# Attention of a decoder layer: three jobs in flight, and the maxima subtracted on TensorE instead of VectorE

## The chip, the core and the metric

The kernel runs on one core of a Trainium2 chip. The metric is the device time of one execution in microseconds. The kernel before took 458.98 us, the median of three runs (457.58 to 459.45). Engine names are those of the profile: PE is TensorE, DVE is VectorE, ACT is ScalarE, POOL is GpSimd, SP is SyncE, which here only issues DMAs.

## What is computed

Six residual blocks, each followed by a layer norm, on x of shape (8, 128, 128) and a context of 77 rows for each of the 8 batches. Only the first two are touched by the change:

```python
x = _layernorm(x + _L0_attn_ref(x, L0_attn_Wq, L0_attn_Wk, L0_attn_Wv), axis=-1)
x = _layernorm(x + _L0_xattn_ref(x, ctx_1024, ctx_1024, L0_xattn_Wq, L0_xattn_bq, ...), axis=-1)
x = _layernorm(x + _L0_ffn_ref(...), axis=-1)      # routed experts
x = _layernorm(x + _L1_attn_ref(...), axis=-1)     # nearest keys in a window
x = _layernorm(x + _L1_xattn_ref(x, ctx_1024), axis=-1)
x = _layernorm(x + _L1_ffn_ref(...), axis=-1)      # quantised
```

`_L0_attn_ref` is self-attention with 16 heads of 8 (128 queries, 128 keys of the same batch) without biases. `_L0_xattn_ref` is cross-attention with 16 heads of 8 from the result of the first block to the 77 context rows, with biases on q, k and v and an output projection Wo with bias bo.

## The kernel before

The work of the two attention blocks is cut into eight jobs: self-attention and cross-attention of four pairs of batches. Inside a job the two batches are called p = 0 and 1. A job has these steps:

- PE projects x (or, for cross-attention, the transposed result of self-attention, and the context) to keys and queries in float32. They are laid out in 4 groups of 128 rows so that 4 heads can be multiplied beside each other, and each number is split into a bfloat16 high part (ACT, `keep_high`) and the rest (DVE `split_self`, or POOL for cross-attention, whose bias DVE adds first in `add_bias`). Values are projected and split alike (`keep_high_values`, `low_values`).
- `max_scores`: PE multiplies queries by keys once, and `row_maxes` on DVE finds the largest score of each row, four instructions for each p.
- `turn_maxes`: PE transposes these maxima by a multiplication with the identity. `lower_queries`: DVE subtracts them from a spare row of the queries, so that the next product has the maximum already taken off.
- `exp_scores` on PE and `exps_of` on ACT: the scores again, transposed, and their exponentials, four instructions for each p.
- The exponentials are split into a high half (the top 16 bits, read in place) and a low part, for j = 0, 1 by POOL (`low_probs`) and j = 2, 3 by DVE (`split_probs`).
- `weigh`: 64 matmuls of 9 columns for each p sum values and the row total. DVE divides, adds x and finds the layer norm's statistics, POOL takes the power -1/2 (`power`), DVE applies it (`layernorm_apply`). Cross-attention transposes its result and multiplies it by Wo between the division and the sum (`turn`, `output_projection`).

A round works on one self job (s, of pair t + 1) and the cross job of the pair before it (c, of pair t), one set of work buffers for each kind. There is a first round with a self job alone, a hardware loop (`Fori`) of three rounds with both, and a last round with a cross job alone. Within a round every engine runs the steps in an order written by hand, and all engines come to its end before much of the next round can start. PE's round is: keys and queries of s, maxima of s, projections of c, maxima of c, then four units of exponentials and weighing, with the output projection of c between them.

The eight PSUM banks are 0 to 3 for the scores (one for each j), 4 and 5 for the queries, values, turned maxima and weighted sums of self-attention, and 6 and 7 for the same of cross-attention and for the self keys (`OWN`, `SELF_KEYS`). Inputs of each pair are loaded within the loop by SP. After attention the router, the experts and the other blocks follow; the change leaves them as they are.

## Time and profile before

| what | value |
|---|---|
| median of three runs | 458.98 us (457.58 to 459.45) |
| the profiled execution | 457.7 us, of which the span from the first to the last instruction is 455.9 us |
| attention, from the start to the last layer norm | 0 to 178.9 us |
| the three rounds with both kinds | start at 36.83, 75.52 and 113.42 us, the last round at 151.2 us |
| mean granted clock of TensorE | 0.658 of full |

The page names each engine's busy time over the whole span. For this change only the first 178.9 us count, so the views are taken of that stretch or of one round of it. A group's row gives the busy time in all and the mean of one instruction in ns, then the idle time of the engine just before and what ended it.

### The profile page before, as it was taken

The page shows a single profiled execution, that of the slowest core. Times are in us where ns is not written, and L with a number is a line of the kernel's source. Part 1 is how long each engine was busy: PE and PEld are TensorE (multiplying, and loading weights), DVE is VectorE, ACT ScalarE, POOL GpSimd, SP SyncE. Part 2 cuts the span into 40 slices and gives each one's busy share as a digit, 9 for nine tenths or more (in the row PEclk, how much of TensorE's full clock was granted, in tenths as well). Part 3 has the DMA queues.
Part 4 walks back from the last instruction along what each step waited for, and adds up shares of the span by engine and source line. Part 5 has one row for each costly group of instructions (what it writes and reads, how often), then busy time and mean ns, then how long its engine had stood idle before and what let it go on. Part 6 is the DMA issues. An engine that isn't in the chain of part 4 may idle for free.

```text
span 455.9 us, 10401 instructions
## 1 busy us (share of the span) xinstructions
PE 291.5 (64%) x3613; PEld 235.3 (52%) x3613; DVE 320.1 (70%) x1383; ACT 168.7 (37%) x316; POOL 185.9 (41%) x256
## 2 busy tenths in 40 slices
PE   0579599779868658269950576377866786575322
PEld 0458378559646546149850254356754575464001
DVE  0678777886886573875006546999999999636685
ACT  0334352253443331023320257356655564122341
POOL 5041372364344541077750414556655555101001
PEclk9958656755955755569995658666777665565555
DMA  7700000100010000024612000000000000000001
GB/s 282 241 14 12 20 4 13 30 12 12 0 30 0 23 1 24 1 57 143 185 61 93 0 1 3 1 2 2 1 0 0 0 0 1 0 1 0 1 0 46
DMA packets 13616, 15.01 MB, mean 33 GB/s; under 512 B 3663, under 2 KB 10425, under 8 KB 13459
## 3 DMA queue, kind: packets, MB, share of 16 engines
q1 hardware_dynamic: 12563, 12.75, 8.9%
q0 software_dynamic: 1024, 1.89, 1.4%
q8 instruction: 16, 0.26, 0.2%
q14 instruction: 13, 0.11, 0.1%
HBM read 11.18 MB, written 3.67 MB: 33 GB/s over the span
## 4 chain that ended last, share of the span: by engine, by line
DVE 39%; PE 30%; issue 13%; POOL 8%; ACT 4%; DMA 3%; SPq 1%; DVEq 1%; POOLq 0%; ACTq 0%
DVE hT L1757 11%; DVE best L1755 9%; PE bank L680 6%; POOL parts_all L490 5%; PE bank L893 4%; DVE self_max L1394 3%; PE bank L906 3%; PE bank L842 2%; PE bank L938 2%; DMA wa<-pack_a 1%; PE bank L763 1%; PE bank L762 1%; DVE h_max L1865 1%; DVE x_all L1684 1%; PE bank L748 1%
## 5 line engine op out<-in xcount | busy, mean ns | idle before, releaser
L1757 DVE MATCH_REPLACE8 hT<-best,hT 128x96 f32<-128x96 f32 x192 | 44.0, 241 | 0.0
L490 POOL TENSOR_TENSOR parts_all<-probs_odd 128x512 bf16<-128x512 f32 (+1 forms) x16 | 20.0, 1269 | 44.6 <-ACT probs_odd L1146 44.6
L1001 PE MATMUL bank<-wa,kept 128*96 128x128 f32 x64 | 13.5, 380 | 34.3 <-DVE kept L1767 34.3
L1755 DVE MAX8 best<-hT 128x8 f32<-128x96 f32 x192 | 32.9, 243 | 0.0
L680 PE MATMUL bank<-xT_in,wa 128*128 128x128 f32 x128 | 24.1, 374 | 10.5 <-DMA wa<-pack_a 10.5
L1146 ACT ACTIVATE probs_odd<-bank 128x512 f32<-128x512 f32 (+1 forms) x32 | 16.4, 596 | 34.2 <-PE bank L734 34.2
L1001 PEld LDWEIGHTS bank<-wa,kept 128*96 128x96 f32 x64 | 10.1, 173 | 36.5 <-DVE kept L1767 36.2
L538 POOL TENSOR_TENSOR rstd<-var,neg_half 128x4 f32<-128x4 f32 x8 | 8.2, 1031 | 50.5 <-DVE var L1678 50.5
L680 PEld LDWEIGHTS bank<-xT_in,wa 128*128 128x128 f32 x128 | 23.4, 287 | 10.5 <-issue 10.5
L1010 PEld LDWEIGHTS bank<-vw,hid 96*32 96x32 f32 x512 | 23.4, 155 | 8.6 <-ACT hid L1266 8.6
L1010 PE MATMUL bank<-vw,hid 96*32 96x17 f32 x512 | 24.3, 216 | 5.6 <-ACT hid L1266 5.6
L524 POOL DMA_INDIRECT uT<-xb_dram,pair x16 | 17.8, 1110 | 18.2 <-issue 17.6
L1409 DVE TENSOR_TENSOR parts_all<-probs_all 128x512 bf16<-128x512 f32 (+1 forms) x16 | 21.2, 1366 | 5.5 <-ACT probs_all L1146 5.5
L490 POOL TENSOR_TENSOR parts_all<-probs_all 128x512 bf16<-128x512 f32 (+1 forms) x16 | 22.2, 1408 | 6.2 <-ACT probs_all L1146 6.2
L1266 ACT ACTIVATE hid<-bank 96x512 f32<-96x512 f32 x16 | 9.3, 592 | 33.9 <-PE bank L1001 33.9
L587 POOL TENSOR_TENSOR parts_all<-best,probs_all 128x768 f32<-128x768 f32 x8 | 11.9, 1486 | 23.1 <-DVE best L1755 23.1
L1394 DVE TENSOR_REDUCE self_max<-bank 128x4 bf16<-128x512 f32 x32 | 19.9, 688 | 0.6 <-PE bank L708 0.6
L498 POOL TENSOR_TENSOR cross_qT<-q_full,cross_q_high 128x512 bf16<-128x512 f32 x8 | 9.1, 1157 | 25.8 <-ACT cross_q_high L1127 25.7
L1409 DVE TENSOR_TENSOR parts_all<-probs_odd 128x512 bf16<-128x512 f32 (+1 forms) x16 | 14.7, 960 | 6.6 <-ACT probs_odd L1146 6.6
L530 POOL DMA_INDIRECT y_dram<-k_all,pair x16 | 15.8, 987 | 7.2 <-issue 4.6
L893 PE MATMUL bank<-xbT,w_in 128*128 128x256 f32 x64 | 17.5, 421 | 1.9 <-ACT xbT L1198 0.9
L1666 DVE COPY k_all<-bank 128x256 f32<-128x256 f32 x8 | 3.4, 424 | 21.2 <-PE bank L906 21.2
(324 smaller groups left out, 1032.6 us busy)
## 6 DMA issues: line engine op xcount, KB each, us to landing
w_in<-w SPq DMA_DIRECT2D x16, 256.0 KB, 2.8
wb<-pack_b SPq DMA_DIRECT2D x1, 1405.5 KB, 9.2
y_dram<-x3T_all SPq DMA_DIRECT2D x2, 512.0 KB, 6.5
xb_dram<-x_all SPq DMA_DIRECT2D x16, 64.0 KB, 1.6
got_all<-y_dram SPq DMA_DIRECT2D x2, 512.0 KB, 4.3
wa<-pack_a SPq DMA_DIRECT2D x1, 776.0 KB, 6.2
wa<-pack_a SPq DMA_DIRECT2D x1, 641.5 KB, 4.5
xT_in<-x_cols SPq DMA_DIRECT2D x8, 64.0 KB, 1.9
```

The costliest lines, as they stand in the source:

```text
L490: g.tensor_tensor(p_low[at][j][0:K], probs[at][j][0:K], p_high[at][j][0:K], ALU.subtract).then_inc(S("probs01_ready"), 1)
L524: g.indirect_dma_start(out=xb_all[:, e, h, :], out_offset=None, in_=xb_dram, in_offset=bass.IndirectOffsetOnAxis(ap=pair[:, e, h:h + 1], a ...
L530: g.indirect_dma_start(out=y_dram, out_offset=bass.IndirectOffsetOnAxis(ap=pair[:, e, h:h + 1], axis=0), in_=yb_all[:, e, h, :], in_offset ...
L680: last = mm(bank[dst_bank][:, gi * width:(gi + 1) * width], w[:, gi * P:(gi + 1) * P], src[:], start=True, stop=True)
L893: last = mm(bank[2 + 2 * p + c // 2][:, (c % 2) * CAP:(c % 2 + 1) * CAP], w1_in[p][:, c * P:(c + 1) * P], xbT[p][:], start=True, stop=True)
L1001: last = pe.transpose(bank[3 + h][0:SEEN, i * P:(i + 1) * P], kept[p][:, 4 * h + i, :], ident)
L1010: last = mm(bank[5][32 * q:32 * q + 32, h * (HE + 1):(h + 1) * (HE + 1)], keptT[:, q // 2 * 4 + gi * 2 + q % 2, 32 * j:32 * j + 32], vw[p] ...
L1146: sc.activation((probs_all, probs_odd)[at][0:K, j * G * T:(j + 1) * G * T], bank[j][0:K, :], ACT.Exp, scale=SCALE[share.a]).then_inc(S("ex ...
L1394: v.tensor_reduce(maxes[a][p][:, :, 32 * j + MAXROW], bank[j][:, 0:G * K].rearrange("q (g k) -> q g k", g=G), AX.X, ALU.max).then_inc(S("m ...
L1409: v.tensor_tensor(p_low[at][j][0:K], probs[at][j][0:K], p_high[at][j][0:K], ALU.subtract).then_inc(S("probs23_ready"), 1)
L1755: step = v.max(best[p][:, r, i, :], src[:, i, :])
L1757: step = v.match_replace(work[p][:, i, :], best[p][:, r, i, :], src[:, i, :], TAKEN)
```

## The change

The eight jobs become one list (`ORDER`), and a stage works on up to four of them at once: w is projected, y has its maxima taken, x is exponentiated and weighed, z gets its output projection and layer norm. There are eleven stages, written out without a loop, and in each the steps of the four jobs are interleaved by hand on every engine.

The parts:

- PSUM banks are dealt out anew. Maxima have banks 0 and 1, exponentials 2 and 3 (two j at a time instead of four). Banks 4 and 5 (`WORK`, one for each p) carry the keys, then the queries, then the values of w and then the turned maxima of y. Banks 6 and 7 take the weighted sums of alternate jobs.
- `row_maxes` writes the maxima negated. `turn_maxes` first multiplies the identity by the queries of y (512 columns) and then adds the turned maxima to them in PSUM. ACT copies the result over the queries (`lower_queries`); the DVE subtraction is gone.
- POOL splits j = 0, 1, 2 of the exponentials, DVE only j = 3.
- Division, sum and the variance of the two p are one instruction each instead of two; so is the power.
- The value bias of cross-attention and the bias bo become one row, found once at the start (`find_output_bias`) and added to x1 by POOL (`add_output_bias`); the bias matmuls of each job are gone.
- All of x is loaded at the start, as rows and as columns, ahead of the second part of `wa`, for which PE's first matmul waits before and after. The layer norm of cross-attention writes `x2_all` directly; a POOL copy is gone.

```diff
@@ -316,17 +312,13 @@
-        OWN = {"self": (4, 5), "cross": (6, 7)}
-        SELF_KEYS = (6, 7)
...
+                self.set = i % 3
+                self.sums = bank[6 + i % 2]
...
+        ORDER = [("self", 0), ("self", 1), ("self", 2), ("cross", 0), ("self", 3), ("cross", 1), ("cross", 2), ("cross", 3)]
+        JOBS = [Job(i, a, u) for i, (a, u) in enumerate(ORDER)]
+        def stages(stage):
+            known = [None] * 3 + JOBS + [None] * 3
+            for i in range(len(JOBS) + 3):
+                stage(*known[i:i + 4])
...
+                sp.dma_start(xT_all[:, b * T:(b + 1) * T], x_cols[b]).then_inc(S("xT_loaded"), 16)
             sp.dma_start(wa[:, 0:COLS_A["wq2"][0]], pack_a[:, 0:COLS_A["wq2"][0]]).then_inc(S("wa_loaded"), 16)
-                sp.dma_start(x_in[p][:], x_rows[p]).then_inc(S(f"x_loaded{p}"), 16)
+            sp.dma_start(xT_all[:, 2 * T:TOK].rearrange("d (b t) -> d b t", b=B - 2), x_cols[2:B].rearrange("b d t -> d b t")
+                         ).then_inc(S("xT_more_loaded"), 16)
+            sp.dma_start(x_all[:], x_rows.rearrange("b t d -> t b d")).then_inc(S("x_loaded"), 16)
             sp.dma_start(wa[:, COLS_A["wq2"][0]:WIDTH_A], pack_a[:, COLS_A["wq2"][0]:WIDTH_A]).then_inc(S("wa2_loaded"), 16)
+            sp.dma_start(cT_all[:], ctx_cols.rearrange("b d c -> d b c")).then_inc(S("cT_loaded"), 16)
             sp.dma_start(wb[:], pack_b).then_inc(S("wb_loaded"), 16)
-            sp.dma_start(cT_all[:], ctx_cols.rearrange("b d c -> d b c")).then_inc(S("ctx_loaded"), 16)
...
+            def low_probs(job, p):
+                for j in (0, 1, 2):
+                    pool.wait_ge(S("exp_ready"), job.before(p) * 4 + (j + 1))
+                    g.tensor_tensor(p_low[p][j][0:job.K], probs[p][j][0:job.K], p_high[p][j][0:job.K], ALU.subtract
+                                    ).then_inc(S("probs012_ready"), 1)
...
+            def stage(z, x, y, w):
+                if z and z.a == "self":
+                    power(z)
+                if x:
+                    low_probs(x, 0)
+                if w and w.a == "cross":
+                    low_queries(w, 0)
+                    low_queries(w, 1)
+                    low_keys(w, 0)
+                    low_keys(w, 1)
+                if z and z.a == "cross":
+                    power(z)
+                if x:
+                    low_probs(x, 1)
+                if w and w.a == "cross":
+                    if w.u == 0:
+                        pool.wait_ge(S("out_bias_ready"), 2)
+                    add_output_bias(w)
+            stages(stage)
...
-            def turn_maxes(share, p):
-                a = share.a
-                pe.wait_ge(S("max_ready"), share.scored(p) * 4)
-                pe.wait_ge(S(f"{a}_v_done"), share.n(p))
-                for gi in range(G):
-                    last = mm(bank[OWN[a][p]][:, gi * T:(gi + 1) * T], maxes[a][p][:, gi, :], ident_bf[:],
-                              start=True, stop=True)
-                last.then_inc(S("max_turned"), 1)
...
+            def turn_maxes(job, p, later):
+                pe.wait_ge(S("max_ready"), job.done(p) * 4)
+                user = later if later else job
+                pe.wait_ge(S(f"{user.a}_v_done"), user.n(p))
+                mm(bank[WORK[p]][:], ident_bf[:], job.qT(p)[:].rearrange("q g t -> q (g t)"), start=True, stop=False)
+                for gi in range(G):
+                    last = mm(bank[WORK[p]][:, gi * T:(gi + 1) * T], maxes[p][:, gi, :], ident_bf[:],
+                              start=False, stop=(gi == G - 1))
+                last.then_inc(S("max_turned"), 1)
...
+            def stage(z, x, y, w):
+                if x:
+                    exp_scores(x, 0, 0)
+                if y:
+                    max_scores(y, 0, 0)
+                if z and z.a == "cross":
+                    turn_attention(z)
+                if w:
                     for p in (0, 1):
-                        project(s, "k", p)
+                        if w.a == "cross":
+                            turn_x1(w, p)
                     for p in (0, 1):
-                        if c:
-                            pe.wait_ge(S("self_sum_done"), s.n(p) - 2)
-                        project(s, "q", p)
-                if s:
-                    max_scores(s, 0, first=True)
-                if c:
-                    for p in (0, 1):
-                        if s:
-                            pe.wait_ge(S("self_k_ready"), s.n(p))
-                        turn("x1", c.n(p), x1[p][:], OWN["cross"][p])
-                    project(c, "q", 0)
-                    project(c, "q", 1)
-                if s:
-                    project_values(s, 0)
-                    project_values(s, 1)
-                    max_scores(s, 1, first=False)
-                if c:
-                    project(c, "k", 0)
-                    project(c, "k", 1)
-                    project_values(c, 0)
-                    project_values(c, 1)
-                for p in (0, 1):
-                    if s:
-                        turn_maxes(s, p)
-                    if c:
-                        max_scores(c, p, first=(p == 0 and not s))
-                if c:
-                    turn_maxes(c, 0)
-                    turn_maxes(c, 1)
-                units = [(share, p) for share in (c, s) if share for p in (0, 1)]
-                last_scored = c if c else s
-                pe.wait_ge(S("max_ready"), last_scored.scored(1) * 4)
-                exp_scores(*units[0], 0, first=True)
-                exp_scores(*units[0], 2, first=True)
-                for i, unit in enumerate(units):
-                    if i + 1 < len(units):
-                        exp_scores(*units[i + 1], 0)
-                        exp_scores(*units[i + 1], 2)
-                    if both and i == 2:
-                        turn("attn2", c.n(1), attn["cross"][1], OWN["cross"][1])
-                    weigh(*unit, 0)
-                    weigh(*unit, 2)
-                    if both and i == 1:
...
+            def lower_queries(job, p):
+                act.wait_ge(S("max_turned"), job.done(p))
+                sc.activation(job.qT(p)[:].rearrange("q g t -> q (g t)"), bank[WORK[p]][:], ACT.Copy
+                              ).then_inc(S("qm_ready"), 1)
...
-            def lower_queries(share, p):
-                dve.wait_ge(S("max_turned"), share.scored(p))
-                qf = qT[share.a][p][:].rearrange("q g t -> q (g t)")
-                v.tensor_tensor(qf, qf, bank[OWN[share.a][p]][:], ALU.subtract).then_inc(S("qm_ready"), 1)
...
+            def row_maxes(job, p, j0):
+                for j in (j0, j0 + 1):
+                    dve.wait_ge(S("scores"), job.before(p) * 4 + (j + 1))
+                    v.tensor_reduce(maxes[p][:, :, 32 * j + MAXROW],
+                                    bank[j % 2][:, 0:G * job.K].rearrange("q (g k) -> q g k", g=G), AX.X, ALU.max,
+                                    negate=True).then_inc(S("max_ready"), 1)
+            def split_probs(job, p):
+                dve.wait_ge(S("exp_ready"), job.before(p) * 4 + J)
+                v.tensor_tensor(p_low[p][3][0:job.K], probs[p][3][0:job.K], p_high[p][3][0:job.K], ALU.subtract
+                                ).then_inc(S("probs3_ready"), 1)
...
+            def stage(z, x, y, w):
+                if y:
+                    row_maxes(y, 0, 0)
+                if z and z.a == "self":
+                    layernorm_apply(z)
+                if w:
+                    first_parts(w, 0)
+                    first_parts(w, 1)
+                if x:
+                    split_probs(x, 0)
+                if z and z.a == "cross":
+                    cross_sum(z)
+                if y:
+                    row_maxes(y, 0, 2)
+                if w:
+                    second_parts(w, 0)
+                    second_parts(w, 1)
+                if z and z.a == "cross":
+                    row_stats(z)
+                if y:
+                    row_maxes(y, 1, 0)
+                if w:
+                    low_values(w, 0)
+                    low_values(w, 1)
+                if x:
+                    split_probs(x, 1)
+                if y:
+                    row_maxes(y, 1, 2)
+                if z and z.a == "cross":
+                    layernorm_apply(z)
+                if x:
+                    divide(x)
+                if x and x.a == "self":
+                    self_sum(x)
+                    row_stats(x)
             steps = Steps("step")
```

These are rows of the order in which each engine gets its instructions. First DVE, in the kernel before, within the loop body: the end of the maxima and the exponentials of the cross job, then of the self job.

```order
L1402 TENSOR_TENSOR cross_qT<-cross_qT,bank 128x512 [waits max_turned]
L1400 REGISTER_ALU
L1402 TENSOR_TENSOR cross_qT<-cross_qT,bank 128x512 [waits max_turned]
L1402 TENSOR_TENSOR self_qT<-self_qT,bank 128x512 [waits max_turned]
L1409 TENSOR_TENSOR parts_all<-probs_odd 77x512 [waits exp_ready] x2
L1409 TENSOR_TENSOR parts_all<-probs_all 77x512 [waits exp_ready] x2
L1419 RECIPROCAL cross_rec<-bank 128x16 [waits weighed] x2
```

And DVE in the changed kernel, the whole of the sixth stage (x is the first cross job, y the last self job, w the second cross job); `max` are the maxima of y, `q_full`, `k_full` and `v_low` belong to w, `parts_all` to x:

```order
L1394 TENSOR_REDUCE max<-bank 128x4 [waits scores] x2
L1368 TENSOR_SCALAR got_all<-y_sum,self_mv,self_rstd 128x128 [waits ln_rstd]
L1368 TENSOR_SCALAR got_all<-y_sum,self_mv,self_rstd 128x128
L1381 TENSOR_TENSOR q_full<-bank,wa 128x512 [waits cross_q_proj] x2
L1401 TENSOR_TENSOR parts_all<-probs_all 77x512 [waits exp_ready]
L1394 TENSOR_REDUCE max<-bank 128x4 [waits scores] x2
L1381 TENSOR_TENSOR k_full<-bank,wa 128x308 [waits cross_k_proj] x2
L1394 TENSOR_REDUCE max<-bank 128x4 [waits scores] x2
L1388 TENSOR_TENSOR v_low<-bank,v_high 77x16x8 [waits cross_high] x2
L1401 TENSOR_TENSOR parts_all<-probs_odd 77x512 [waits exp_ready]
L1394 TENSOR_REDUCE max<-bank 128x4 [waits scores] x2
```

The subtraction of the maxima has gone from DVE, one split for each p is left of two, and each stands between pairs of maxima of another job, so an instruction that waits holds up those of two other jobs.

Second PE. Before, in the loop body, the projections stand together at the head of the round:

```order
L680 MATMUL bank<-xT_in,wa 128x128 [waits xT_loaded0]
L680 MATMUL bank<-xT_in,wa 128x128 x3
L680 MATMUL bank<-xT_in,wa 128x128 [waits xT_loaded1]
L680 MATMUL bank<-xT_in,wa 128x128 x3
L773 ISA
L680 MATMUL bank<-xT_in,wa 128x128 [waits self_sum_done]
```

In the changed kernel, from the head of the same sixth stage on (behind its first eight matmuls for the exponentials and eight for the maxima):

```order
L761 MATMUL bank<-wa,got_all 128x128 [waits x1_ready,qm_ready,self_v_done] x2
L677 MATMUL bank<-x1T,wa 128x128 [waits x1_copied]
L677 MATMUL bank<-x1T,wa 128x128 x3
L677 MATMUL bank<-x1T,wa 128x128 [waits x1_copied]
L677 MATMUL bank<-x1T,wa 128x128 x3
L728 MATMUL bank<-qT,kT 77x128 [waits exp_ready]
L728 MATMUL bank<-qT,kT 77x128 x7
L702 MATMUL bank<-kT,qT 128x128 [waits max_ready]
L702 MATMUL bank<-kT,qT 128x128 x7
L677 MATMUL bank<-cT_all,wa 128x77 [waits cT_loaded,cross_q_full]
```

The scores of x and y now stand between the two projections of w, and the second projection waits until DVE has emptied the bank of the first.

Third SP, before:

```order
L395 DMA wa<-pack_a 128x1283
L397 DMA x_in<-x_rows 128x128
L398 DMA cT_in<-ctx_cols 128x77
L397 DMA x_in<-x_rows 128x128
L398 DMA cT_in<-ctx_cols 128x77
L399 DMA wa<-pack_a 128x1552
```

And in the changed kernel:

```order
L398 DMA wa<-pack_a 128x1283
L399 DMA x_all<-x_cols 128x6x128
L401 DMA x_all<-x_rows 128x8x128
L402 DMA wa<-pack_a 128x1552
```

Six batches of columns and eight of rows now stand ahead of the second part of `wa`, where two of rows and two of context stood.

## Rows read from the trace of the kernel before

**Rows 1.** The page, parts 1 and 2: busy time of two engines, the granted clock.

```profile
PE 291.5 (64%) x3613; PEld 235.3 (52%) x3613; DVE 320.1 (70%) x1383; ACT 168.7 (37%) x316; POOL 185.9 (41%) x256
PEclk9958656755955755569995658666777665565555
```

**Rows 2.** Windows: start and end of a stretch, length, busy time (instructions), clock, DMA.

```profile
0.00:36.83 36.83, 18.03 (x254) 16.06 (x255) 17.32 (x36) 9.50 (x17) 12.32 (x32) 0.79 0.50 170
75.52:113.42 37.90, 30.75 (x490) 25.36 (x490) 29.89 (x68) 15.21 (x32) 16.84 (x18) 0.64 0.06 16
0.00:178.90 178.90, 127.46 (x1961) 104.64 (x1962) 122.50 (x274) 62.94 (x130) 73.32 (x97) 0.66 0.14 44
```

**Rows 3.** Waits in the three loop rounds: who waited for whom, us, times, longest.

```profile
ACT probs_odd L1146 <- PE bank L734: 21.6, 6, 5.9
...
DVE parts_all L1409 <- ACT probs_all L1146: 5.5, 3, 1.8
```

**Rows 4.** Groups by form, DVE, 0 to 179 us.

```profile
L1394 DVE TENSOR_REDUCE self_max<-bank 128x4 bf16<-128x512 f32 x32 | 19.9, 688 | 0.6 <-PE bank L708 0.6
L1394 DVE TENSOR_REDUCE cross_max<-bank 128x4 bf16<-128x308 f32 x32 | 13.1, 478 | 1.5 <-PE bank L708 1.4
...
L1402 DVE TENSOR_TENSOR cross_qT<-cross_qT,bank 128x512 bf16<-128x512 bf16 x8 | 5.5, 683 | 0.5
...
L1380 DVE TENSOR_TENSOR q_full<-bank,wa 128x512 f32<-128x512 f32 x8 | 5.2, 684 | 3.1 <-PE bank L680 3.1
```

**Rows 5.** The tile parts_all: duration in ns, least, median, most.

```profile
L1409 DVE TENSOR_TENSOR parts_all<-probs_odd x16: 679/720/1528, 27.0 to 166.3; 128x512 bf16<-128x512 f32 x8, 77x512 bf16<-77x512 f32 x8
L490 POOL TENSOR_TENSOR parts_all<-probs_all x16: 1041/1482/1527, 28.6 to 168.7; 128x512 bf16<-128x512 f32 x8, 77x512 bf16<-77x512 f32 x8
L1409 DVE TENSOR_TENSOR parts_all<-probs_all x16: 691/1520/1528, 29.1 to 169.2; 128x512 bf16<-128x512 f32 x8, 77x512 bf16<-77x512 f32 x8
```

**Rows 6.** Timeline, ACT and POOL: start, length, group.

```profile
81.49 1.33 ACT L1127 ACTIVATE cross_q_high<-q_full,wa 128x512 bf16<-128x512 f32 x2 [2.69 <-DVE q_full L1380]
82.39 2.27 POOL L498 TENSOR_TENSOR cross_qT<-q_full,cross_q_high 128x512 bf16<-128x512 f32 x2 [6.91 <-ACT cross_q_high L1127]
...
94.86 2.06 ACT L1146 ACTIVATE probs_all<-bank 77x512 f32<-77x512 f32 x4
```

**Rows 7.** Timeline, PE, second loop round (a projection matmul has two records).

```profile
78.69 2.05 PE L680 MATMUL bank<-x1T,wa 128*128 128x128 f32 x16 [0.26 <-ACT x1T L1113]
...
91.52 0.61 PE L719 MATMUL bank<-ident_bf,cross_max 128*128 128x128 bf16 x4 [1.17 <-DVE cross_max L1394]
...
95.61 0.19 PE L748 MATMUL bank<-cross_v_high,probs_odd 77*128 77x9 bf16 x1
...
97.44 0.17 PE L751 MATMUL bank<-cross_v_low,parts_all 77*128 77x9 bf16 x1
...
108.79 4.96 PE L680 MATMUL bank<-xT_in,wa 128*128 128x128 f32 x23
```

**Rows 8.** Windows of 2 us in that round, columns as in rows 2.

```profile
84.00:86.00 2.00, 1.12 (x6) 0.63 (x7) 1.61 (x5) 1.14 (x3) 0.97 (x2) 1.00 0.00 0
86.00:88.00 2.00, 2.00 (x27) 1.30 (x26) 0.93 (x3) 0.48 (x3) 1.18 (x2) 0.50 0.09 19
...
112.00:114.00 2.00, 2.00 (x14) 2.00 (x14) 1.52 (x4) 0.87 (x2) 1.43 (x4) 0.68 0.08 24
114.00:116.00 2.00, 1.39 (x25) 1.02 (x24) 1.80 (x4) 1.28 (x2) 0.00 (x0) 1.00 0.00 0
```

**Rows 9.** Timeline, SP and PE, the start of the kernel.

```profile
4.02 0.43 SPq L399 DMA_DIRECT2D wa<-pack_a  x1
...
10.51 5.62 PE L680 MATMUL bank<-xT_in,wa 128*128 128x128 f32 x32 [10.51 <-DMA wa<-pack_a]
```

**Rows 10.** DMA issues up to 40 us: KB each, us from issue to landing.

```profile
wa<-pack_a SPq DMA_DIRECT2D x1, 776.0 KB, 6.2
```

**Rows 11.** Windows of 1 us behind the start: DMA share and GB/s are last.

```profile
10.00:11.00 1.00, 0.49 (x2) 0.52 (x3) 0.00 (x0) 0.00 (x0) 0.00 (x0) 1.00 1.03 439
```

677 lines of the change are left out of this document (291 added, 386 removed).

## The prediction

> **What bounds the kernel now.** The page comes first: no engine is full over the whole span (DVE 70%, PE 64%), and the granted clock of TensorE moves between half and full [rows 1]. The change lies in the attention blocks alone, so the windows by round come next. Attention ends at 178.9 us, and a loop round takes 37.9 us for two jobs, in which PE is busy for 30.8 us, DVE for 29.9, POOL for 16.8 and ACT for 15.2 [rows 2]. Two engines at about 80% with neither full means that the hand-overs count: the waits of the three loop rounds show ACT idle for 21.6 us until PE's scores come, up to 5.9 us at a time, and DVE idle for 5.5 us until ACT's exponentials come [rows 3]. Those are the seams between the maxima phase and the exponentials phase, and filling them is what three jobs in flight can do.
>
> **What the change takes off and puts on.** DVE loses the subtraction of the maxima: 16 instructions of 0.68 us in all, 0.6 back to back, 9.6 us [rows 4]. It also loses 16 of 32 splits of exponentials, which take 0.72 us when DVE is alone and 1.52 us when POOL works beside it [rows 5]: between 11 and 24 us. The merged instructions of division and layer norm save the fixed part of some seven small ones a job; no row has the wide forms, so between nothing and 2 us a job, and I take 1. PE gains 16 matmuls of 512 columns; no such row exists. Four of 128 columns take 0.61 us [rows 7], so it costs between nothing on top and 0.6 us; I take 0.35, 5.6 us in all. PE loses the bias matmuls of cross-attention, 16 at 0.26 to 0.43 us (a projection matmul at the full and the half clock, from the records in rows 7), 4 to 7 us. ACT gains 16 copies, 11 us at the 0.66 us of a copy of 512 columns [rows 6], and has room. POOL goes from 32 to 48 splits, of 1.04 to 1.48 us each [rows 5]: 16 to 24 us more, also with room on average.
>
> On work alone a job would then need about 15 us of PE (30.8 us a round now, for two jobs, and as much added as taken off) and about 12 of DVE, against 19 us now, and attention would end 30 us sooner. I don't take that, because the new order makes chains. One PSUM bank for each p now carries keys, queries, values and turned maxima one after another, and each hand-over queues behind other jobs' work.
>
> **One stage walked through.** I take the sixth stage (w and x cross-attention, y self), from PE's first scores at 0. PE's prices are in rows 7: 16 records of projection take 2.05 us at the full clock, 23 take 4.96 at half (so 3.4 us for 16), four turned maxima 0.61, half of a p's weighing (32 matmuls, of which 64 take 1.83) 0.9. A set of eight score matmuls costs PE 0.3 us. ACT's pair of exponentials takes 1.1, a pair of maxima on DVE 1.2 (0.8 for 77 keys) [rows 4, 6].
> - 1.1: PE has done scores of x and y and turned x1; ACT has copied it.
> - 4.5: queries of w projected, both p, at the half clock.
> - 6.1: DVE adds the bias to p = 1, ACT makes its high part.
> - 7.2: exponentials j = 2, 3 of x, which stand behind that on ACT.
> - 8.6: DVE's split, 1.4 beside POOL. 9.8: the second pair of maxima. 10.6: bias of the keys.
> - 11.4: high part of the keys on ACT. 12.5: exponentials j = 0, 1 of the other p.
> - POOL follows with three splits at 1.25, to 16.3, after the four splits of w (1.15 each for queries, 0.75 for keys [rows 6]) that end at 12.5.
> - 17.2: last weighing. 18.1: the turned maxima of y.
>
> So 18.1 us. A stage whose w is a self job has no POOL splits for w and no bias step; the same walk gives 15.0. The fourth and the eighth need x1 of a self job whose layer norm ends only in the same stage: 2.5 more, 20.6 and, with 77-key maxima in y, 19.8. The seventh has the transposes and Wo of a cross job between (2.1 more, 0.8 less for maxima, the rest rounding): 19.7. The first three stages fill: 10.0 (keys, then queries, then values of one bank, one after another), 11.8, 15.7. The last three drain: 12, 10 and 5.6. Sum: 37.5 + 20.6 + 15.0 + 18.1 + 19.7 + 19.8 + 27.6 = 158.3.
>
> **The start.** PE's first matmul waits for the second part of wa, issued at 4.02 us and landed 6.2 us later, so PE starts at 10.5 [rows 9, 10]. In the changed kernel 0.9 MB of x stand ahead of it, 0.2 MB did. At the 439 GB/s of that time [rows 11] the 0.7 MB more cost 1.6 us; x comes in rows of 512 bytes, whose rate no row shows alone, so I take 2.5, between 0 (all overlaps, and the issue is one step earlier) and 5. PE starts at 13.0.
>
> **The sum.** 13.0 + 158.3 = 171.3 against 178.9: 7.6 us less. The POOL copy before the router goes too, 0.3. What follows attention is the same. The profiled execution took 457.7 us (1.8 more than its span), so 449.8; the median of the runs is 1.3 above that execution, so 451.1. I say 451. What hides edits costed at nothing: ACT's copies lie under the last weighing; without that cover they cost 0.7 a stage, 5.6. POOL's extra splits are hidden for j = 0, 1 under the projections; for the second p of a cross w they are the chain itself.
>
> **Rivals.**
> 1. The clock stays full. It fell behind the stretch from 84 to 86 us, in which PE was busy for 1.12 us of 2, and came back behind five us of projections [rows 7, 8]. If the closer packing holds it, the projections, turned maxima and Wo of the eight jobs save about 2.5 us each, 20 us: 431. For it: PE has no long idle stretch in a self stage of my walk. Against it: in the cross stages it waits 1.6 us for POOL ahead of the second p's weighing, more than the 0.9 us of idleness that the clock fell behind, and it was 0.64 in the mean of a loop round [rows 2]. The Trainium skill speaks against it too ("TensorE: Matmul & The Clock Gate", A second HAM failure mode: psum-queue depth-cycling): an engine that cycles through banks with short idle spells between groups of matmuls swings between the two rates. By that rule this case would not come and the sum would stay at 451.
> 2. The bank loop is slower than walked, and the kernel ends slower. Four hand-overs on a WORK bank each stand behind a pair of maxima or a split on DVE (1.2 or 1.5 us). If each stage loses one more such place, 1.5 us times eight is 12 us: 463. For it: the rows of the order put DVE's split, which waits for ACT, ahead of maxima and key bias, which PE waits for. Against: I have counted two of these already. It decides from the point where the five middle stages take 20.2 us in the mean (178.9 less 13.0, 37.5 and 27.6, over five); my walk has 18.6.
> 3. The stages gain nothing net, the filled seams being paid back in the serial banks and the later start: 459. It needs a mean of 19.7 to 20.6 in the middle stages.
> 4. DVE and POOL slow each other more than walked. A split has 0.72 against 1.52 us on DVE and 1.04 against 1.48 on POOL [rows 5]. Every split at 1.5 on both engines adds 0.75 to POOL's chain in the four cross stages and 0.1 elsewhere, 3.5 us: 454.5, inside my forecast's own range. A sentence of the Trainium skill bears on this ("GPSIMD Engine Reference", 1. Specifications): GpSimd shares its SBUF interfaces with VectorE, with contention where a VectorE instruction has two SBUF inputs, as a split has.
>
> **Chances and range.** The forecast (444 to 456, with rival 4 inside) 0.42; full clock or nearly so (429 to 444) 0.22; nothing net 0.13; slower 0.23. A measurement of this kernel tells about 0.5% from no change, 2.3 us. Faster by over 0.5% is then the forecast less its edge and the first rival, 0.62; within 0.5%, 0.15; slower, 0.23. For eight in ten the range goes from 432, near the full-clock case, to 464, just past the second rival, and leaves out about one in ten on either side. The forecast's own range is 444 to 456.
>
> **What would show it.** The first projection at 12 to 15 us. The first maxima some 10 us behind it. Eight groups of the copy over the queries on ACT about 15 to 20 us apart, the widest steps where w is a cross job. DVE under 100 us busy within attention, against 122.5 [rows 2]. POOL waited for by PE ahead of the second weighing in cross stages. Splits on DVE mostly at 1.5 us. The granted clock at half in most of each stage: if it is full in most windows, my sum is too high by up to 20 us. If the middle stages are under 16 us with the clock at half, the chain that I walked isn't the one that ends last; if they are over 20, rival 2 holds. A first matmul later than 18 us would also break the sum.

## The result, and the profile after

The changed kernel takes 460.8 us in the median of 20 runs, and the kernel before, beside it, 458.2. The ratio is 1.0047 with a 95% interval of 1.0028 to 1.0066: slower by about half a per cent, where 451 was forecast. The medians here and below are of all runs; the ratios leave out the few executions that were slow together with a lower granted clock (among them one of twelve in the eleventh experiment and three of six in the tenth). The profiled execution of the changed kernel took 458.7 us, 2.1 less than the median, with a span of 456.9.

Two stretches of the changed kernel, in the columns of [rows 2]: attention to its end, and what follows it.

```profile
0.00:181.84 181.84, 136.50 (x1945) 116.32 (x1953) 107.33 (x210) 73.61 (x144) 80.84 (x104) 0.67 0.13 43
181.84:456.90 275.06, 161.05 (x1651) 129.34 (x1652) 197.47 (x1110) 105.78 (x186) 112.86 (x158) 0.66 0.09 26
```

Attention ends at 181.8 us instead of 178.9 [rows 2], and the walk had it at 171.3. What follows is the same work: 275.1 us here, 277.0 before, and 275.3 to 278 in the traces of the first three experiments. So a change of a microsecond or two in the time of a whole trace need not come from attention, and the experiments are read by the end of attention too. DVE is relieved, 122.5 to 107.3 us of work, and PE has 9.0 us more, at nearly the same clock.

Where the time is can be read from PE's first exponential scores of each stage. Lengths in us:

| stage | walk | changed | the three edits (fifth run) |
|---|---|---|---|
| PE's start | 13.0 | 12.0 | 8.1 |
| first and second | 21.8 | 22.7 | 22.6 |
| third | 15.7 | 16.3 | 16.3 |
| fourth | 20.6 | 21.4 | 20.7 |
| fifth | 15.0 | 15.3 | 15.3 |
| sixth | 18.1 | 21.2 | 19.2 |
| seventh | 19.7 | 19.5 | 19.2 |
| eighth | 19.8 | 22.4 | 19.8 |
| ninth | 12.0 | 13.1 | 13.1 |
| tenth and eleventh | 15.6 | 17.9 | 17.9 |

Of the 11.5 us by which the stages exceed the walk, the sixth and the eighth have 5.7. The waits of PE from 22 to 182 us say for whom (who waited for whom, us in total, times, longest):

```profile
PE bank L702 <- DVE max L1394: 9.0, 6, 3.2
PE bank L761 <- DVE got_all L1368: 5.9, 4, 2.6
PE bank L749 <- POOL parts_all L468: 5.8, 10, 1.3
```

The first two are DVE, the engine that the change relieved. The timeline of the sixth stage (start, length, group, in brackets the idle time ahead) shows what DVE does before the longest but one of these waits:

```profile
95.40 1.04 POOL L468 TENSOR_TENSOR parts_all<-probs_all 77x512 bf16<-77x512 f32 x1 [3.85 <-ACT probs_all L1144]
95.84 3.37 DVE L1401 TENSOR_TENSOR parts_all<-probs_all 77x512 bf16<-77x512 f32 x1 [1.75 <-ACT probs_all L1144]
...
96.40 2.27 POOL L473 TENSOR_TENSOR qT<-q_full,q_high 128x512 bf16<-128x512 f32 x2
```

One split of exponentials on DVE takes 3.37 us. POOL runs from 95.40 to 98.67 us with no gap, and DVE's split ends 0.54 us behind it, at 99.21: about the 0.69 us that the split takes alone. It did not run slowly beside POOL, it was held through the rest of one POOL instruction and through two more. The maxima stand behind it and PE behind them:

```profile
99.13 1.28 DVE L1394 TENSOR_REDUCE max<-bank 128x4 bf16<-128x512 f32 x2
...
100.56 0.61 PE L702 MATMUL bank<-kT,qT 32*128 32x128 bf16 x8 [3.08 <-DVE max L1394]
```

The eighth stage has the same split of 3.37 us at 138.63. The fourth and the seventh stage have the same order of instructions, and there it went otherwise:

```profile
61.01 1.04 POOL L468 TENSOR_TENSOR parts_all<-probs_all 128x512 bf16<-128x512 f32 x1 [6.13 <-ACT probs_all L1144]
61.46 1.15 DVE L1401 TENSOR_TENSOR parts_all<-probs_all 128x512 bf16<-128x512 f32 x1 [1.76 <-ACT probs_all L1144]
62.01 2.72 POOL L473 TENSOR_TENSOR qT<-q_full,q_high 128x512 bf16<-128x512 f32 x2
```

DVE's split waits only for the POOL instruction that is running, ends 0.56 us behind it, and POOL's next one is held instead: the two low parts take 2.72 us where they took 2.27. What decides which engine goes next is not shown. In the fourth and seventh stage x is a self job, in the sixth and eighth a cross job, and no run separates that from other differences.

The other victim is the layer norm of a self job, here in the fourth stage: two instructions, 0.60 us together where POOL is idle (at 181.24 us), take 1.77, and PE waits for each.

```profile
52.83 2.05 POOL L468 TENSOR_TENSOR parts_all<-probs_all 128x512 bf16<-128x512 f32 x2
53.19 1.77 DVE L1368 TENSOR_SCALAR got_all<-y_sum,self_mv,self_rstd 128x128 f32<-128x128 f32 x2
...
54.11 0.45 PE L761 MATMUL bank<-wa,got_all 128*128 128x128 f32 x1 [2.16 <-DVE got_all L1368]
```

By form, over attention, the held instructions stand out of their neighbours (busy us, mean ns, idle before):

```profile
L1394 DVE TENSOR_REDUCE max<-bank 128x4 bf16<-128x512 f32 x32 | 20.6, 687 | 4.1 <-PE bank L702 4.0
...
L1401 DVE TENSOR_TENSOR parts_all<-probs_all 77x512 bf16<-77x512 f32 x4 | 9.4, 2350 | 8.8 <-ACT probs_all L1144 8.8
L1368 DVE TENSOR_SCALAR got_all<-y_sum,self_mv,self_rstd 128x128 f32<-128x128 f32 x8 | 7.6, 987 | 0.1
L1381 DVE TENSOR_TENSOR q_full<-bank,wa 128x512 f32<-128x512 f32 x8 | 5.5, 692 | 10.8 <-PE bank L677 10.7
...
L1375 DVE TENSOR_TENSOR qT<-bank,q_high 128x512 bf16<-128x512 f32 x8 | 5.3, 682 | 1.8 <-ACT q_high L1119 1.8
```

Maxima, read from PSUM, and the bias add, whose large input is in PSUM, take what they took before (687 and 692 ns against 688 and 684 [rows 4]). The split of the queries takes one large input from PSUM and one from SBUF, and isn't held either: one of its eight runs from 44.05 us on, inside a POOL split that starts at 43.95, in 0.68 us. The two kinds that are held take all their large inputs from SBUF.

### The profile page after: what moved, and what is told of

Its sections match the earlier page's. It is cut to its first block, busy times and chain, and to the rows that moved or that the text cites. A ratio compares the mean times of both kernels' runs of the same rounds, so it can differ in the third digit from the quotient of the medians.

```text
span 456.9 us, 9930 instructions
## 1 busy us (share of the span) xinstructions
PE 297.6 (65%) x3594; PEld 245.7 (54%) x3603; DVE 304.8 (67%) x1319; ACT 179.4 (39%) x330; POOL 193.7 (42%) x262
## 4 chain that ended last, share of the span: by engine, by line
DVE 43%; PE 31%; issue 8%; ACT 7%; POOL 5%; DMA 4%; SPq 0%; DVEq 0%; POOLq 0%; ACTq 0%
DVE hT L1698 11%; DVE best L1696 9%; PE bank L677 7%; PE bank L891 4%; PE bank L904 3%; DVE parts_all L1401 3%; DVE max L1394 3%; POOL parts_all L468 2%; DMA wa<-pack_a 2%; PE bank L840 2%; ACT probs_all L1144 2%; PE bank L728 2%; PE bank L936 2%; DVE h_max L1806 1%; DVE x_all L1625 1%
## 5 line engine op out<-in xcount | busy, mean ns | idle before, releaser
L1394 DVE TENSOR_REDUCE max<-bank 128x4 bf16<-128x512 f32 (+1 forms) x64 | 34.4, 580 | 6.4 <-PE bank L702 6.3
L677 PE MATMUL bank<-x_all,wa 128*128 128x128 f32 x128 | 23.5, 356 | 13.5 <-DMA wa<-pack_a 12.0
L677 PEld LDWEIGHTS bank<-x_all,wa 128*128 128x128 f32 x128 | 21.5, 261 | 14.6 <-issue 12.1
L752 PE MATMUL bank<-v_low,parts_all 128*128 128x9 bf16 (+1 forms) x256 | 29.4, 168 | 0.0
L751 PE MATMUL bank<-v_high,parts_all 128*128 128x9 bf16 (+1 forms) x256 | 29.4, 168 | 0.0
L468 POOL TENSOR_TENSOR parts_all<-probs_odd 128x512 bf16<-128x512 f32 (+1 forms) x24 | 25.9, 1103 | 6.2 <-ACT probs_odd L1144 6.1
L752 PEld LDWEIGHTS bank<-v_low,parts_all 128*128 128x128 bf16 (+1 forms) x256 | 26.0, 102 | 0.0
L751 PEld LDWEIGHTS bank<-v_high,parts_all 128*128 128x128 bf16 (+1 forms) x256 | 26.0, 102 | 0.0
L1401 DVE TENSOR_TENSOR parts_all<-probs_all 128x512 bf16<-128x512 f32 (+1 forms) x8 | 14.0, 1748 | 12.9 <-ACT probs_all L1144 12.9
L1144 ACT ACTIVATE probs_odd<-bank 128x512 f32<-128x512 f32 (+1 forms) x32 | 17.2, 588 | 10.7 <-PE bank L728 10.7
L702 PE MATMUL bank<-kT,qT 32*128 32x128 bf16 (+1 forms) x256 | 15.3, 252 | 9.1 <-DVE max L1394 9.0
```

The lines of the kernel that those rows point to most:

```text
L468: g.tensor_tensor(p_low[p][j][0:job.K], probs[p][j][0:job.K], p_high[p][j][0:job.K], ALU.subtract).then_inc(S("probs012_ready"), 1)
L677: last = mm(bank[WORK[p]][:, gi * width:(gi + 1) * width], w[:, gi * P:(gi + 1) * P], src, start=True, stop=True)
L751: mm(out_h, p_low[p][j][0:K, gi, :], job.v_high(p)[0:K, h, :], start=False, stop=False)
L752: last = mm(out_h, p_low[p][j][0:K, gi, :], job.v_low(p)[0:K, h, :], start=False, stop=True)
L1144: sc.activation((probs_all, probs_odd)[p][0:K, j * G * T:(j + 1) * G * T], bank[2 + j % 2][0:K, :], ACT.Exp, scale=SCALE[job.a]).then_inc( ...
L1394: v.tensor_reduce(maxes[p][:, :, 32 * j + MAXROW], bank[j % 2][:, 0:G * job.K].rearrange("q (g k) -> q g k", g=G), AX.X, ALU.max, negate=T ...
```

## The experiments

Theory 1: POOL's longer uninterrupted runs hold DVE. Theory 2: the hand-overs over one bank for each p are too slow by themselves. Theory 3: the later start. Theory 4: the subtraction by PE and ACT costs. The first four runs take them one by one.

**First: the start.**

```diff
+            sp.dma_start(wa[:, COLS_A["wq2"][0]:WIDTH_A], pack_a[:, COLS_A["wq2"][0]:WIDTH_A]).then_inc(S("wa2_loaded"), 16)
             sp.dma_start(xT_all[:, 2 * T:TOK].rearrange("d (b t) -> d b t", b=B - 2), x_cols[2:B].rearrange("b d t -> d b t")
                          ).then_inc(S("xT_more_loaded"), 16)
             sp.dma_start(x_all[:], x_rows.rearrange("b t d -> t b d")).then_inc(S("x_loaded"), 16)
-            sp.dma_start(wa[:, COLS_A["wq2"][0]:WIDTH_A], pack_a[:, COLS_A["wq2"][0]:WIDTH_A]).then_inc(S("wa2_loaded"), 16)
```

> The changed kernel, with the second part of wa issued ahead of the two large parts of x. The changed kernel's first TensorE instruction came at 11.97 us, 1.46 later than before. If this later start is a cost of its own (the forecast put it at 2.5 us), the first projection comes at about 10.5 us and the end is 1.5 us earlier: about 459.3 where the changed kernel has 460.8. The rival, that the first stages wait for x in any case, leaves the start earlier and the end where it is.

457.5 us, 3.3 less than the changed kernel (ratio to before 0.9982, 0.9949 to 1.0015). PE starts at 8.28 us, earlier than the kernel before too, and attention ends at 177.6, 4.2 earlier. The stages keep their lengths within 0.6. The start passes through to the end, and it was worth twice what I expected: I had PE start at about 10.5, as in the kernel before, where 0.2 MB of x and context stood between the two parts of wa, and now nothing does.

**Second: POOL behind DVE's split.**

```diff
                 if w and w.a == "cross":
+                    if x:
+                        pool.wait_ge(S("probs3_ready"), x.done(0))
                     low_queries(w, 0)
```

> The changed kernel, with one wait added: in a cross stage POOL starts on the low part of the queries only after DVE's first split of exponentials. Theory 1 (a DVE instruction that reads SBUF is held for as long as POOL's instructions beside it run back to back): the two splits of 3.37 us, in the fifth and seventh stage, fall to 1.1 to 1.5, TensorE's waits of 3.1 and 3.2 us for the maxima behind them shrink by about 2 each, and the end comes 3 to 4.4 us earlier, at 456.5 to 458. Theory 2 (the hand-overs over one bank for each p are too slow whatever DVE does): POOL's chain only starts later, and the time stays within 1 us of the changed kernel or is 1 to 2 us longer.

455.3 us, 5.5 less than the changed kernel (ratio 0.9947, 0.9918 to 0.9975). The stages named "fifth and seventh" there are the sixth and the eighth of the table, counted from nought. The same place in the trace of this kernel:

```profile
95.77 1.14 DVE L1403 TENSOR_TENSOR parts_all<-probs_all 77x512 bf16<-77x512 f32 x1 [1.75 <-ACT probs_all L1146]
96.83 1.28 DVE L1396 TENSOR_REDUCE max<-bank 128x4 bf16<-128x512 f32 x2
96.99 2.27 POOL L473 TENSOR_TENSOR qT<-q_full,q_high 128x512 bf16<-128x512 f32 x2 [0.63 <-DVE parts_all L1403]
...
98.26 0.61 PE L704 MATMUL bank<-kT,qT 32*128 32x128 bf16 x8 [0.81 <-DVE max L1396]
```

POOL starts 0.6 us later, DVE's split falls from 3.37 to 1.14, and PE's wait from 3.08 to 0.81. The sixth stage goes from 21.2 to 19.0 us, the eighth from 22.4 to 21.2, and attention ends at 177.8, 4.0 earlier; the rest of the 5.5 is not in the attention of these two traces. The wait was added in all four cross stages, and the fourth, whose split was not held, stays at 21.4. An added wait made the kernel faster; theory 2 said it would not.

**Third: POOL behind the layer norm.**

```diff
                 if z and z.a == "self":
                     power(z)
+                    pool.wait_ge(S("x1_ready"), z.n(1))
                 if x:
                     low_probs(x, 0)
```

> The changed kernel, with one wait added: in a stage where a self job ends, POOL starts on the splits of exponentials only after DVE has applied the layer norm to both halves. Theory 1 (POOL holds DVE): the applies of 1.7 to 2.2 us fall to about 0.6, TensorE's waits of 2.2 and 2.6 us for x1 in the fourth and eighth stage shrink by 1 to 1.5 each, and the end comes 2 to 3 us earlier. Theory 2: POOL's splits come later and the weighing with them, so that the gain in x1 is given back, and the time is within 1 us of the changed kernel.

458.7 us, 2.1 less (ratio 1.0026, 1.0001 to 1.0052, which overlaps that of the changed kernel, so that the time alone doesn't show the gain). The applies fall to 341 ns each, PE waits 3.7 us for them instead of 5.9, and attention ends at 178.3, 3.5 earlier:

```profile
L1369 DVE TENSOR_SCALAR got_all<-y_sum,self_mv,self_rstd 128x128 f32<-128x128 f32 x8 | 2.4, 341 | 0.1
```

Part of the gain in this trace is the clock: the fourth stage is 1.7 us shorter at a mean granted clock of 0.67, where the changed kernel had 0.50 in it. And PE's wait for the maxima grows from 9.0 to 10.7 us while that for x1 falls by 2.2. That the layer norm is no longer held is shown; what it is worth by itself is not.

**Fourth: the kernel before with only the new subtraction.** Two jobs stay in flight.

```diff
+                mm(bank[OWN[a][p]][:], ident_bf[:], qT[a][p][:].rearrange("q g t -> q (g t)"), start=True, stop=False)
...
+                sc.activation(qT[share.a][p][:].rearrange("q g t -> q (g t)"), bank[OWN[share.a][p]][:], ACT.Copy
+                              ).then_inc(S("qm_ready"), 1)
...
-                v.tensor_tensor(qf, qf, bank[OWN[share.a][p]][:], ALU.subtract).then_inc(S("qm_ready"), 1)
```

> The kernel before with two jobs in flight, and only the second part of the change: the maxima are subtracted from the queries by TensorE in PSUM (the queries added by one matmul with the identity for each p) and ScalarE copies the result over the queries. If this part is good by itself, DVE has some 9.6 us less of work in attention and the end comes 1 to 6 us earlier than before. If it is the part that costs (theory 4), the matmul of 512 columns and the ScalarE copy lie on the seam that ScalarE and DVE wait for, 16 times 0.1 to 0.3 us, and the kernel is 1 to 5 us slower than before.

463.8 us, 5.8 slower than before (ratio 1.0106, 1.0063 to 1.0150), just past the 1 to 5 us that theory 4 said. DVE's wait for ACT's exponentials of the odd p in the loop rounds grows, first before, then here:

```profile
DVE parts_all L1409 <- ACT probs_odd L1146: 3.2, 3, 1.1
```

```profile
DVE parts_all L1413 <- ACT probs_odd L1152: 10.1, 3, 3.4
```

The relieved engine waits for the loaded one. I had counted ACT's 11 us of copies as hidden; in the old order, all four copies of a round stand ahead of its exponentials.

**Fifth: the three edits together.** The diffs of the first three.

> The changed kernel with the three edits of the first experiments together (the second part of wa first, POOL behind DVE's split in cross stages, POOL behind the layer norm). Against the changed kernel they gave 3.3, 5.5 and 2.1 us by themselves. If theory 1 (POOL holds DVE) is the cause of the missing gain and the three losses lie one behind the other on the same chain, they add up: attention ends at 171 to 172.5 us, where the forecast had it, and the time is 450 to 452. If they share one wait (the eighth stage is in two of them), or a bank hand-over takes over (theory 2), the sum is 5 to 8 and the time 453 to 456.

451.3 us (ratio 0.9824, 0.9787 to 0.9861), 9.5 less than the changed kernel where the single gains add up to 10.9, and within what theory 1 said for the three together (450 to 452, attention to 171 to 172.5). Attention, and the fourth stage within it:

```profile
0.00:172.32 172.32, 137.72 (x1945) 117.40 (x1953) 96.42 (x210) 73.59 (x144) 80.13 (x104) 0.65 0.14 45
```

```profile
47.02:67.73 20.71, 18.17 (x240) 16.05 (x242) 12.24 (x27) 8.78 (x18) 11.72 (x12) 0.50 0.00 1
```

DVE is busy for 10.9 us less than in the changed kernel, with the same 210 instructions: time in which it was held is counted as busy. The same stage with the same 1.7 us wait for x1 took 19.7 us in the third run's trace, at the clock of 0.67, and 20.7 here at 0.50, which is why the gains don't add to the last microsecond.

**Sixth: the new subtraction undone in the changed kernel.** DVE subtracts again; three jobs stay in flight.

```diff
-                mm(bank[WORK[p]][:], ident_bf[:], job.qT(p)[:].rearrange("q g t -> q (g t)"), start=True, stop=False)
...
-                sc.activation(job.qT(p)[:].rearrange("q g t -> q (g t)"), bank[WORK[p]][:], ACT.Copy
-                              ).then_inc(S("qm_ready"), 1)
...
+                v.tensor_tensor(qf, qf, bank[WORK[p]][:], ALU.subtract).then_inc(S("qm_ready"), 1)
```

> The changed kernel with one part undone: DVE subtracts the turned maxima from the queries in place again, TensorE adds no queries in PSUM and ScalarE copies nothing; three jobs stay in flight. This part alone made the kernel before 5.8 us slower. Theory 4 (the part costs here too): TensorE has 16 matmuls of 0.61 us less between the last maxima and the next stage, and the kernel is 3 to 6 us faster than the changed one. Theory 1 with the part harmless: DVE is the engine that is late, 16 more instructions of 0.6 us on it bring nothing or cost: within 1 us of the changed kernel, or up to 4 us slower.

465.6 us, 4.8 slower than the changed kernel (ratio 1.0124, 1.0086 to 1.0162), a little more than the up to 4 that I gave it. Theory 4 falls for the changed kernel. PE is as busy in attention as it was (136.4 us against 136.5), ACT has 9.3 us less, DVE 8.2 more, and PE's wait for x1 grows from 5.9 to 9.0 us: DVE was late, and more work on it is paid for.

```profile
PE bank L760 <- DVE got_all L1358: 9.0, 4, 4.1
PE bank L702 <- DVE max L1384: 8.4, 7, 2.9
```

**Seventh: the three edits and the sixth's.**

> The three edits and the undone subtraction together. If the four losses are apart from one another, the time is that of the three edits less what undoing the subtraction gave by itself (3 to 6 us, about 446 to 448). If undoing it only helped because DVE was late there, or if it didn't help, this is the time of the three edits or 1 to 3 us more.

450.6 us (ratio 0.9806, 0.9760 to 0.9853), no different from the three edits. With DVE no longer held, 16 subtractions on DVE cost as much as 16 matmuls of 0.6 us and 16 copies of 0.6. Whether this part of the change is good depends on whether DVE is held.

**Eighth: the exponentials of j = 2, 3 earlier**, on top of the three edits.

```diff
-                    for p in (0, 1):
-                        project(w, "k" if w.a == "self" else "q", p)
+                    project(w, "k" if w.a == "self" else "q", 0)
                 if x:
                     exp_scores(x, 0, 2)
+                if w:
+                    project(w, "k" if w.a == "self" else "q", 1)
```

(and the same on ACT, around the high part of the second p)

> The three edits, and in every stage the exponentials of x for the heads 2 and 3 of the first p move ahead of the second p's first projection, on TensorE, and ahead of its high part on ScalarE. The walk had these exponentials wait behind both projections (3.4 us for two at the half clock, the second 1.7) and the bias. If DVE's split and the maxima behind it are the chain of a stage, the six middle stages are 1 to 1.5 us shorter each and the time is 4 to 8 us under the three edits' (443 to 447). If the projections themselves are the chain (theory 2, the bank loop), the second projection comes 0.6 us later and the time is the same or up to 3 us longer.

452.6 us (ratio 0.9836, 0.9794 to 0.9878): no gain. The fifth, seventh and eighth stage are 1.0 to 1.1 us shorter than with the three edits, the others from the first to the sixth 0.4 to 1.2 longer. My view that this seam is the chain of all six middle stages was wrong. The six runs had mean granted clocks of 0.635 to 0.654, those of the three edits 0.643 to 0.672, so how much of the gain the clock took back stays open.

**Ninth: two splits on DVE and two on POOL**, as before the change, on top of the three edits.

```diff
-                for j in (0, 1, 2):
+                for j in (0, 1):
                     pool.wait_ge(S("exp_ready"), job.before(p) * 4 + (j + 1))
...
+                for j in (2, 3):
+                    dve.wait_ge(S("exp_ready"), job.before(p) * 4 + (j + 1))
```

> The kernel of the three edits, with one more of four splits of exponentials back on DVE (two on each engine, as in the kernel before). In the three edits' trace TensorE waits 3.2 us for POOL's splits and 8.3 us for DVE's maxima and layer norm. If DVE is still the late engine, 16 more splits of 0.7 to 1.1 us on it come between maxima, the middle stages are 1 to 2 us longer and the time is 5 to 12 us over the 451.3 of the three edits: then the change's move of splits to POOL was worth that. If POOL's chain ends a stage, it is 1 to 4 us faster.

447.4 us (ratio 0.9797, 0.9749 to 0.9845). If DVE was still late, 5 to 12 us more than the three edits were expected; that did not come. The other case, POOL's chain ending a stage, had 1 to 4 us less. The kernel before took 457.9 beside this run and 459.1 beside the three edits, and the intervals overlap, so what is shown is that moving the 16 splits to POOL brings nothing. (POOL's added wait for DVE stands behind both of DVE's splits here.) Attention ends at 167.7 us:

```profile
0.00:167.68 167.68, 130.59 (x1945) 110.98 (x1953) 102.88 (x226) 73.33 (x144) 64.01 (x88) 0.70 0.14 46
```

POOL has 16.1 us less, DVE 6.5 more, and PE 7.1 less for the same 1945 matmuls, since the mean clock is 0.70 against 0.65. How much of the 4.6 us by which attention ends earlier than with the three edits is the order and how much the clock stays open.

**Tenth: the seventh and the eighth together.**

> The kernel of the three edits with the earlier exponentials and with DVE's subtraction in place, which gave 452.6 and 450.6 against 451.3 by themselves. TensorE is busy 141.6 of the 171.7 us to the end of attention, at a mean clock of 0.65. If its work is now the bound, taking 16 matmuls of 0.61 us off it pays where its waits are gone: 446 to 449. If both edits only move waits between TensorE and DVE, it is 450 to 453.

455.4 us in the median of six runs (ratio 0.9865, 0.9799 to 0.9930, from the three shortest). Those three took 447.9, 452.4 and 454.5 us at a mean granted clock of 0.663, 0.646 and 0.637, the other three 456.3 to 458.6 at 0.637 to 0.623: the time goes with the clock, and the kernel can't be ranked against the three edits. The 446 to 449 that would have shown PE's work as the bound came in one run of six, the one with the highest clock, and whether PE's work is the bound stays open.

**Eleventh: the kernel before with wa's second part behind its first** (control).

```diff
             sp.dma_start(wa[:, 0:COLS_A["wq2"][0]], pack_a[:, 0:COLS_A["wq2"][0]]).then_inc(S("wa_loaded"), 16)
+            sp.dma_start(wa[:, COLS_A["wq2"][0]:WIDTH_A], pack_a[:, COLS_A["wq2"][0]:WIDTH_A]).then_inc(S("wa2_loaded"), 16)
```

> The kernel before with the second part of wa issued behind the first (control for the first of the three edits). The first TensorE instruction was at 10.51 us and would come at about 8.2, as in the changed kernel with that edit. If the start shifts everything, the kernel before gains 2.3 us too (about 456.8), and of the 7.8 us by which the three edits beat it, 5.5 are left to the order of the work. If x or the context lands too late instead, it stays within 1 us of 459.

456.3 us (ratio 0.9957, 0.9932 to 0.9982), 1.6 less than before in the same call. PE starts at 8.57. Of the three edits' 1.8%, some 0.4% would be there without the change.

**Twelfth: the layer norm ahead of the first maxima**, on top of the three edits.

```diff
+                if z and z.a == "self":
+                    layernorm_apply(z)
                 if y:
                     row_maxes(y, 0, 0)
-                if z and z.a == "self":
-                    layernorm_apply(z)
```

> The kernel of the three edits, with DVE's layer norm of a self job ahead of the first pair of maxima instead of behind it. TensorE waits 1.9 and 1.8 us for x1 in the fourth and eighth stage; the pair of maxima takes 0.9 to 1.4. If that chain ends last, the two waits shrink by about 1 us each and the time is 1 to 2 us under 451.3. If the maxima are then late by as much (DVE waits up to 0.7 us for POOL's power ahead of it), there is no change or up to 2 us more.

450.1 us (ratio 0.9830, 0.9787 to 0.9872). The median is 1.2 less than with the three edits, but so is that of the kernel before beside it (457.9 against 459.1), and the ratios are alike: no gain. PE's wait for x1 is 3.4 us against 3.7, and its wait for the maxima 5.7 against 3.7. The edit moves the wait from one to the other.

## Why the prediction was wrong

**What bounds the kernel:** read rightly. Hand-overs count, and the seams were filled: ACT's wait for PE's scores, 21.6 us before [rows 3], is spread over the stages.

**What comes off and goes on:** the instructions came off and went on as counted, but not all at their prices. PE was to gain as much as it lost, and has 9.0 us more in attention at nearly the same clock. Its wide matmul, taken as 0.35 us between nothing and 0.6, has records of 0.60 us each, though some of that overlaps with its neighbours:

```profile
L712 PE MATMUL bank<-qT,ident_bf 128*128 128x512 bf16 x8 | 4.8, 603 | 2.6 <-DVE max L1394 2.6
```

(The trace keeps eight of the sixteen.) At 0.60 instead of 0.35 the sixteen make 4 us of the 9.0; the rest is not put down to single terms. ACT's copies took 9.6 us where 11 were walked.

**The stage walk: this is the step that failed,** and in it one price: "8.6: DVE's split, 1.4 beside POOL". I took the 1.52 us of [rows 5] as what a split costs beside POOL. In the kernel before, the two engines split pairs at the same time and took turns, so that row shows a wait for part of one POOL instruction. In the new order POOL has its split and then the queries' low parts with no gap. In two of the four cross stages DVE waited for all of them, 3.37 us, 2.0 more than walked; in the other two for one, 1.15. And five of the eight pairs of layer-norm applies took 1.71 to 2.19 us, for which the walk had no such wait at all. Lifting it by two added waits ended attention 4.0 us earlier for the split and 3.5 for the layer norm, one by one, the latter with a higher clock in part, and made the stages 5.7 shorter together. DVE was to be under 100 us busy; it was 107.3, and 96.4 with the hold lifted.

What is left above the walk with the three edits, 11.5 less 5.7, is 5.8 us, for which no cause is shown: 2.3 in the last two stages, 1.1 in the ninth, 1.1 still in the sixth, the others under one each. No experiment took the bank hand-overs (theory 2) by themselves, so they may have a part in it. The hold accounts for about half of the miss in the stages.

**The start:** predicted 13.0, with 0 to 5 as bounds for the added transfer. It was 11.97, 1.5 later than before. The size was a microsecond too high; that it passes through to the end, the first experiment shows.

**The clock:** half in the fourth stage (0.50) and from the ninth on, but 0.72, 0.58, 0.68 and 0.65 in the fifth to eighth, higher than the half at which the walk priced the projections. So the stages would probably have missed the walk by more, had the clock been as low as walked. In the mean of attention it was 0.67. The first rival, full clock, did not come. The Trainium skill ("TensorE: Matmul & The Clock Gate", A second HAM failure mode: psum-queue depth-cycling) tells of an engine that cycles through PSUM banks with short idle spells between groups of matmuls and swings between the two rates. The traces agree in that the granted clock moves between both levels in every kernel here; that the banks are the reason is not shown.

**The rivals:** by its time, the third came: nothing net. The five middle stages have a mean of 20.0, in its band of 19.7 to 20.6, short of the 20.2 from which the second decides. By its mechanism it was in part the fourth, which I priced at 3.5 us by giving every split 1.5. The engines that collide were named; the kind of collision and its size were not: of the 16 splits on DVE eleven took 0.69 to 1.33 us, one 1.48, two 1.78 and two 3.37. A collision is not a longer instruction, but a wait for the other engine's instructions, for one of them or for several in a row. The Trainium skill has this as a rule ("SBUF — State Buffer", Who interferes with whom): the port pair that the two engines share is an exclusive lock, and of a GpSimd instruction and a DVE instruction that needs it, one with two SBUF inputs or in a 2-port mode, the one issued first keeps the pair to its end while the other blocks. The traces agree that DVE blocks, at 3.37 us for the split and 1.71 to 2.19 for a pair of applies, and that reductions, which by the page never contend, are not touched (687 ns). On who goes first they differ, and the measurement decides: DVE's split began at 95.84 us and still came behind POOL instructions that began at 96.40 and 97.51, while the one at 61.46 came ahead of the next. I had read it as contention that stretches.

The forecast of 451 was reached by a kernel with two waits more and one transfer earlier, at 451.3. That this is the forecast's number is luck: it starts 4.9 us earlier than walked and its stages are 5.9 longer.

## What to carry to other kernels

When work moves from DVE to POOL, don't price DVE's SBUF reads by their mean beside POOL. The least is the rest of the POOL instruction that is running, the most seen here is POOL's whole run without a gap; look at what stands behind them. A wait on POOL that lets DVE's short instruction go first can cost POOL 0.6 us and give PE 2.3. And a part that frees an engine is worth what that engine's lateness is worth: the same subtraction on PE and ACT cost 5.8 us alone, saved 4.8 in the changed kernel and did nothing once the hold was lifted.

## What the runs showed of the hardware

- A split on DVE with both large inputs in SBUF was held through the rest of one POOL instruction and two more (3.37 us, twice), and elsewhere only through the rest of one (1.15 us), and then POOL's next was held. A DVE instruction with one of two large inputs in PSUM was not held (0.68 us inside a POOL split). POOL's splits have a median of 1.04 us in the changed kernel, and 1.26 and 1.48 for the two halves in the kernel before, where both engines took turns. Held time counts as busy: DVE 107.3 us against 96.4 for the same instructions.
- The fourth stage, with the same wait of 1.7 us for x1, took 19.7 us with the mean clock at 0.67 and 20.7 at 0.50. The three shortest runs of the tenth kernel differed by 6.6 us along with their granted clock, so that edits worth 2 or 3 us in the waits could not be told apart once the hold was gone.
- The second part of wa, 776 KB, took 8.6 us to land behind 0.9 MB of x, and 5.8 us ahead of it.
